# Criss-cross attention on one core: split weights behind the first block, and a ring of 26 slots in the last image

### What is the reference?

```python
q = einsum('oc,bchw->bohw', Wq, x) + bq
k = einsum('oc,bchw->bohw', Wk, x) + bk
v = einsum('oc,bchw->bohw', Wv, x) + bv
e_h = einsum('bchw,bcgw->bhwg', q, k)        # along a column, diagonal masked
e_h = where(eye, -inf, e_h)
e_w = einsum('bchw,bchv->bhwv', q, k)        # along a row
attn = softmax(concatenate([e_h, e_w], -1), -1)
out_h = einsum('bcgw,bhwg->bchw', v, attn[..., :H])
out_w = einsum('bchv,bhwv->bchw', v, attn[..., H:])
out = gamma[0] * (out_h + out_w) + x
```

### Which lines change?

At the start, gamma, the weights of keys and queries and the first block are loaded first, and the values' weights follow in four slices, each split as it lands (the product with gamma is part of the split). TensorE begins block 0 with keys and queries. In the last image the ring has 26 slots, the 14 new ones in buffers that are not used any more. The bursts come every 24 units and have 24 matmuls instead of every 16 with 16; the 24 narrow matmuls before the sums are gone, one of the two after each turned chunk of columns too, and ScalarE makes all copies of turned columns.

```diff
+    DEEP = SLOTS + KT + 2 + 6 + 2
+    LAST = (B - 1) * UNITS
-    BUSY_SUMS, BUSY_NARROW, BUSY_JOIN, BUSY_ROWS, BUSY_COLS = 24, 24, 16, 1, 2
-    BUSY_UNITS = 16
+    BUSY_SUMS, BUSY_JOIN, BUSY_ROWS, BUSY_COLS = 24, 16, 1, 1
+    BUSY_UNITS = 24
...
+        def slot_of(m):
+            return m % SLOTS if m < LAST else (m - LAST) % DEEP
...
-            sp.dma_start(wv_raw, wv_t.rearrange("(t p) o -> p t o", p=P)).then_inc(params_in, 16)
-            sp.dma_start(wkq_raw, wkq_t.rearrange("(t p) o -> p t o", p=P)).then_inc(params_in, 16)
-            sp.dma_start(gamma[:, :], gamma_d).then_inc(params_in, 16)
...
+            sp.dma_start(gamma[:, :], gamma_d).then_inc(gamma_in, 16)
+            sp.dma_start(wkq_raw, wkq_t.rearrange("(t p) o -> p t o", p=P)).then_inc(wkq_in, 16)
             load_x(sp, 0)
+            for k in range(KT):
+                sp.dma_start(wv_raw[:, k, :], wv_t[k * P:(k + 1) * P, :]).then_inc(wv_in[k], 16)
...
-                for m in range(HALF, AHEAD):
+                ahead = AHEAD if more else DEEP - 1
+                for m in range(HALF, ahead):
                     load_values(first + m)
...
-            for n in range(NB):
+            block_steps(0, 2 * V_STEPS, STEPS)
+            block_steps(0, 0, 2 * V_STEPS)
+            for n in range(1, NB):
                 block(n)
...
                     keep_busy(BUSY_SUMS)
-                    keep_busy(BUSY_NARROW, W)
...
             def keep_cols(b, c):                       # ScalarE
-                act.wait_ge(p_col_turned[1], b * NCH + c + 1)
+                for p in range(2):
+                    if p == 1 or b + 1 == B:
+                        act.wait_ge(p_col_turned[p], b * NCH + c + 1)
...
             split(0)                                   # ScalarE
+            act.wait_ge(gamma_in, 16)
+            for k in range(KT):
+                act.wait_ge(wv_in[k], 16)
+                nc.scalar.activation(w_hi[:, k, :], wv_raw[:, k, :], ACT.Copy,
+                                     scale=gamma[:, 0:1]).then_inc(hi_split, 1)
...
             split(0)                                   # VectorE
+            for k in range(KT):
+                dve.wait_ge(wv_in[k], 16)
+                dve.wait_ge(hi_split, k + 2)
+                nc.vector.scalar_tensor_tensor(w_lo[:, k, :], wv_raw[:, k, :], gamma[:, 0:1],
+                                               w_hi[:, k, :].bitcast(F32), ALU.mult,
+                                               ALU.subtract).then_inc(lo_split, 1)
...
                 for c in range(NCH):
-                    keep_cols(b, c)
+                    if b + 1 < B:
+                        keep_cols(b, c)
```

More of the change, by code:

```diff
@@ L101, in cross_attention @@
         v_out = [sb(f"v_out{t}", [P, C]) for t in range(2)]
+        flat_block = [t[0:H, 2 * j:2 * j + 2, :].rearrange("p t n -> p (t n)")
+                      for t in (x_in[0], x_hi[0].bitcast(F32), x_lo[0].bitcast(F32)) for j in range(2)]
+        spare = ([w_lo[0:H, k, :].bitcast(F32) for k in range(KT)]
+                 + [t[0:H, :, :].bitcast(F32).rearrange("p t o -> p (t o)") for t in (kq_hi, kq_lo)]
+                 + flat_block + [t[0:H, :] for t in v_out])
         max_row = sb("max_row", [W, H])
@@ L118, in ring, with loads_of @@
                 part = ring_a[0:H, s * R * P:(s + 1) * R * P]
+            elif s < SLOTS:
+                part = ring_b[0:H, (s - SPLIT) * R * P:(s - SPLIT + 1) * R * P].bitcast(F32)
             else:
-                part = ring_b[0:H, (s - SPLIT) * R * P:(s - SPLIT + 1) * R * P].bitcast(F32)
+                part = spare[s - SLOTS]
             return part.rearrange("p (r c) -> p r c", r=R)
+        def slot_of(m):
+            return m % SLOTS if m < LAST else (m - LAST) % DEEP
+        def loads_of(m):
+            if m < LAST:
+                return m // SLOTS + 1
+            return (LAST // SLOTS if slot_of(m) < SLOTS else 0) + (m - LAST) // DEEP + 1
         def k_rows(p):
@@ L146, in cross_attention @@
         V_BANK, KQ_BANK, ROW_BANK, COL_BANK = 0, 2, 4, 6
-        params_in = sem("params_in")
-        wv_scaled = sem("wv_scaled")
+        gamma_in = sem("gamma_in")
+        wkq_in = sem("wkq_in")
+        wv_in = [sem(f"wv_in{k}") for k in range(KT)]
+        small_in = sem("small_in")
         hi_split = sem("hi_split")
@@ L184, in cross_attention @@
         p_col_kept = [sem(f"p_col_kept{p}") for p in range(2)]
-        v_in = [sem(f"v_in{s}") for s in range(SLOTS)]
+        v_in = [sem(f"v_in{s}") for s in range(DEEP)]
         att_mm = sem("att_mm")
@@ L267, in load_values @@
                 rows, u = divmod(u, NU)
-                s = m % SLOTS
-                if m >= SLOTS:
+                s = slot_of(m)
+                if m >= LAST + DEEP:
+                    sp.wait_ge(att_mm, m - DEEP + 1)
+                elif m >= LAST + SLOTS:
+                    sp.wait_ge(x_lo_done, B * NB)
+                    sp.wait_ge(v_mm[1], B * NB)
+                    sp.wait_ge(kq_mm, B * NB)
+                elif m >= LAST:
+                    sp.wait_ge(att_mm, LAST)
+                elif m >= SLOTS:
                     sp.wait_ge(att_mm, m - SLOTS + 1)
@@ L286, in store_y @@
                              sum_of(b, ct)[:, r * YR:(r + 1) * YR, :]).then_inc(out_stored[r], 16)
-            sp.dma_start(wv_raw, wv_t.rearrange("(t p) o -> p t o", p=P)).then_inc(params_in, 16)
-            sp.dma_start(wkq_raw, wkq_t.rearrange("(t p) o -> p t o", p=P)).then_inc(params_in, 16)
-            sp.dma_start(gamma[:, :], gamma_d).then_inc(params_in, 16)
[L291 to L294, removed]
+            sp.dma_start(gamma[:, :], gamma_d).then_inc(gamma_in, 16)
+            sp.dma_start(wkq_raw, wkq_t.rearrange("(t p) o -> p t o", p=P)).then_inc(wkq_in, 16)
             load_x(sp, 0)
+            for k in range(KT):
+                sp.dma_start(wv_raw[:, k, :], wv_t[k * P:(k + 1) * P, :]).then_inc(wv_in[k], 16)
+            sp.dma_start(bkq[:, :], bias_kq).then_inc(small_in, 16)
+            sp.dma_start(bv[:, :], bv_d).then_inc(small_in, 16)
             load_x(sp, 1)
+            sp.dma_start(ident[:, :], ident_d).then_inc(small_in, 16)
+            sp.dma_start(diag[:, :], diag_d).then_inc(small_in, 16)
             for n in range(NB):
@@ L300, in _ @@
                 if n == 3:
-                    sp.wait_ge(lo_split, 2)
+                    sp.wait_ge(lo_split, 1 + KT)
                 if 3 <= n < 3 + NY:
@@ L343, in _ @@
                     rows, u = divmod(u, NU)
-                    if k + AHEAD < UNITS:
-                        load_values(first + k + AHEAD)
+                    if k + ahead < UNITS:
+                        load_values(first + k + ahead)
                     r, rest = divmod(u, YR // R)
@@ L367, in _ @@
         def _(pe):
-            pe.wait_ge(params_in, 7 * 16)
-            pe.wait_ge(hi_split, 2)
-            pe.wait_ge(lo_split, 2)
             def block_steps(n, first, last):
@@ L377, in block_steps @@
                     k, term = divmod(i, 3)
-                    if j == 0:
+                    if j == first:
                         pe.wait_ge(x_hi_done, n + 1)
@@ L383, in block_steps @@
                             pe.wait_ge(v_kept[t], n)
+                        if n == 0 and t == 0 and term == 0:
+                            pe.wait_ge(hi_split, k + 2)
+                            pe.wait_ge(lo_split, k + 2)
                         v, w = ((x_hi, w_hi), (x_hi, w_lo), (x_lo, w_hi))[term]
@@ L391, in block_steps @@
                             pe.wait_ge(kq_kept, max(n - 1, 0))
+                        if n == 0 and i == 0:
+                            pe.wait_ge(hi_split, 1)
+                            pe.wait_ge(lo_split, 1)
                         w, v = ((kq_hi, x_hi), (kq_hi, x_lo), (kq_lo, x_hi))[term]
@@ L461, in attend @@
             def attend(m, rows, u):
-                s, bank = m % SLOTS, ROW_BANK + m % 4
+                s, bank = slot_of(m), ROW_BANK + m % 4
                 a = e_row if rows else e_col
-                pe.wait_ge(v_in[s], (m // SLOTS + 1) * 16)
+                pe.wait_ge(v_in[s], loads_of(m) * 16)
                 pe.wait_ge(att_kept, max(m - 3, 0))
@@ L469, in attend, with keep_busy @@
                 mm.then_inc(att_mm, 1)
-            def keep_busy(count, width=C):
+            def keep_busy(count):
                 pe.wait_ge(v_kept[0], B * NB)
                 for _ in range(count):
-                    nc.tensor.matmul(ps[:, V_BANK, 0:width], w_hi[:, 0, 0:P], w_hi[:, 0, 0:width],
-                                     start=True, stop=True)
-            for n in range(NB):
+                    nc.tensor.matmul(ps[:, V_BANK, 0:C], w_hi[:, 0, 0:P], w_hi[:, 0, :], start=True, stop=True)
+            block_steps(0, 2 * V_STEPS, STEPS)
+            block_steps(0, 0, 2 * V_STEPS)
+            for n in range(1, NB):
                 block(n)
+            pe.wait_ge(small_in, 4 * 16)
             for b in range(B):
@@ L528, in _ @@
         def _(act):
```

(27 more changed lines are left out.)

### What does the profiler show before the change?

One profiled execution on the slowest core, in us unless ns is written; L12 is line 12 of the kernel. 1 busy time (PEld: TensorE's weight loads), 2 busy tenths in 40 slices (PEclk: granted clock), 3 DMA queues, 4 the chain that ended last, 5 costly groups with the idle time before them and its releaser, 6 DMA issues.

```text
span 3912.9 us, 68607 instructions
## 1 busy us (share of the span) xinstructions
PE 3854.7 (99%) x27588; PEld 3551.4 (91%) x27588; DVE 2088.1 (53%) x3220; ACT 1117.3 (29%) x1827; POOL 593.3 (15%) x492
## 2 busy tenths in 40 slices
PE   8999999999999999999999999999999999998899
PEld 7888999989999899998999999998999989997798
DVE  2247544674446744466444754457544674446644
ACT  2245211451114511154111631126211352114200
POOL 0025000340004300061000700016000340004100
PEclk9999999999999999999999999999999999999899
DMA  6546699867997589975999759996599866997399
GB/s 183 168 119 204 183 315 319 243 213 223 308 304 241 182 256 307 299 255 164 274 303 323 236 154 285 313 330 200 163 302 326 269 211 198 316 313 254 93 300 273
DMA packets 1002374, 970.70 MB, mean 248 GB/s; under 512 B 55760, under 2 KB 822352, under 8 KB 1002064
## 3 DMA queue, kind: packets, MB, share of 16 engines
q1 hardware_dynamic: 928672, 893.44, 76.8%
q10 hardware_dynamic: 73392, 72.88, 6.1%
HBM read 634.76 MB, written 331.35 MB: 247 GB/s over the span
## 4 chain that ended last, share of the span: by engine, by line
PE 96%; DMA 1%; ACT 1%; POOL 1%; DVE 0%; SPq 0%; issue 0%; POOLq 0%; DVEq 0%; ACTq 0%
PE ps L385 40%; PE ps L467 34%; PE ps L393 11%; PE ps L421 3%; PE ps L432 3%; PE ps L457 2%; PE ps L447 2%; PE ps L475 1%; DMA ring_a<-values 1%; POOL e_row L838 0%; POOL e_col L838 0%; DMA values<-v_out 0%; ACT ring_a L576 0%; ACT e_row L596 0%; ACT ring_a L581 0%
## 5 line engine op out<-in xcount | busy, mean ns | idle before, releaser
L385 PE MATMUL ps<-w_hi,x_hi 128*128 128x512 f32 x1712 | 689.4, 403 | 15.3 <-DVE x_lo L668 15.3
L678 DVE COPY v_out<-ps 128x512 f32<-128x512 f32 x288 | 198.5, 689 | 906.1 <-PE ps L385 704.7
L385 PE MATMUL ps<-w_hi,x_lo 128*128 128x512 f32 x1712 | 673.4, 393 | 0.0
L385 PE MATMUL ps<-w_lo,x_hi 128*128 128x512 f32 x1712 | 671.5, 392 | 0.0
L544 ACT ACTIVATE v_out<-ps 128x512 f32<-128x512 f32 x288 | 171.2, 595 | 1545.7 <-PE ps L385 927.8
L752 DVE SCALAR_TENSOR_TENSOR sums<-ps,gamma_bv,sums 128x384 f32<-128x384 f32 x768 | 460.7, 615 | 281.1 <-PE ps L467 281.1
L749 DVE TENSOR_TENSOR sums<-ps,sums 128x384 f32<-128x384 f32 x768 | 420.5, 556 | 279.5 <-PE ps L467 276.3
L467 PE MATMUL ps<-e_row,ring_a 96*128 96x96 f32 x4096 | 489.6, 279 | 4.1 <-DMA ring_a<-values 2.4
L467 PEld LDWEIGHTS ps<-e_row,ring_a 96*128 96x128 f32 x4096 | 480.5, 196 | 5.5 <-DMA ring_a<-values 3.3
L467 PE MATMUL ps<-e_col,ring_a 96*128 96x96 f32 x4096 | 475.9, 275 | 0.0
L467 PEld LDWEIGHTS ps<-e_col,ring_a 96*128 96x128 f32 x4096 | 468.4, 192 | 0.6
(11 more groups left out here) (71 smaller groups left out, 5547.6 us busy)
## 6 DMA issues: line engine op xcount, KB each, us to landing
ring_a<-values SPq DMA_DIRECT2D x1024, 192.0 KB, 6.3
values<-v_out SPq DMA_DIRECT2D x576, 256.0 KB, 4.0
sums<-x_dram SPq DMA_DIRECT2D x384, 384.0 KB, 7.5
out_dram<-sums SPq DMA_DIRECT2D x384, 384.0 KB, 5.7
ring_b<-values SPq DMA_DIRECT2D x512, 192.0 KB, 6.4
x_in<-x_dram ACTq DMA_DIRECT2D x139, 512.0 KB, 7.5
x_in<-x_dram SPq DMA_DIRECT2D x75, 512.0 KB, 4.6
ring_a<-x_dram SPq DMA_DIRECT2D x74, 512.0 KB, 4.8
```

The lines of the kernel that those rows point to most:

```text
L385: mm = nc.tensor.matmul(ps[:, V_BANK + t, 0:C], v[p][:, k, t * P:(t + 1) * P], w[:, k, :], start=(i == 0), stop=(i == V_STEPS - 1))
L678: nc.vector.tensor_copy(v_out[1][:, :], ps[:, V_BANK + 1, 0:C]).then_inc(v_kept[1], 1)
```

### What were the times without the change?

| what | us |
|---|---|
| median of 3 runs | 3919.61 (3910.95 to 3924.44) |
| the profiled execution | 3915.46 |
| its span in the profile | 3912.9 |
| TensorE busy in it | 3854.7 (99%) |
| VectorE busy | 2088.1 (53%) |
| ScalarE busy | 1117.3 (29%) |
| TensorE's waits put down to another engine or a DMA, the longest | 28.2, 15.3 |

### What was expected?

TensorE was taken to bound the kernel, so time saved at the start or in the last image comes off the end: 5.5 + 6 + 15 = 26.5 us, giving 3893 us; predicted 3894 us, between 3883 and 3912.

### Faster or slower?

Change in run time: -0.78%.

The changed kernel takes 3891.54 us (median of 4 runs, 3883.69 to 3898.97) against 3921.89 us before (4 runs, 3910.95 to 3924.44): a ratio of 0.9922, 95% interval 0.9897 to 0.9947. The profiled execution took 3883.69 us, the fastest of its four; its span is 3881.8 us, 31.1 us shorter than that of before.

A forecast was written before the change was run, and what follows sets the result against it.

The forecast's parts named there:

- the slots: Last image's units: 14 further slots, loaded while the DMA idles, cover about 15 us more of shortage; 15 of 18 us gained.
- The start: Kernel's start: first block's load moved up, landing at 6 us, keys and queries begin near 9 to 10 us; 5.5 us gained.
- Sums and turning: Last image before the units: no wait of about 2 us after the sums, turned chunks start earlier; 6 us gained in all.
- The rival that did not come: Last image's units: clock falls late in each of 8 gaps between bursts, 56 us added, 3964 us; chance of slower 0.08.
- The lesser rival: Last image's units: one stall stays and gives 9 us back; no chance of its own given.

### Why was the prediction right?

The forecast was 3894 us and the time 3891.54 us; the gain was put at 26.5 us, and it was 30.4 us between the medians (31.1 between the profiled spans). Between the profiled executions all three terms came out above their forecast (17.6, 6.8 and 9.0 us for 15, 5.5 and 6), and 2.7 us went the other way in a stretch that was not in the sum.

**The main cause: 26 slots instead of 12 in the last image.** The units there (each loads four rows or columns of values and multiplies them) have nothing beside them. The forecast took 15 us for the slots, because in the kernel before the values came late twice and the clock halved both times. With the ring alone put into the kernel before, the median fell by 17.0 us (ratio 0.9955, interval 0.9940 to 0.9969) and the units from 233.7 to 216.8 us. With 12 slots put back into the changed kernel the units took 245.0 us, and the ratio to the kernel before was 0.9976 (0.9957 to 0.9995) instead of 0.992. Bursts (matmuls whose result nobody reads) of 16 every 16 units in place of 24 every 24 made no difference that the runs can show once the slots were there: ratio 0.9921 (0.9888 to 0.9954), units 222.2 us. Not the spacing of the bursts, then, but the 14 units more that lie ready when the slow loads begin: TensorE uses a unit in 1.12 us with its share of the bursts, so by this estimate they cover about 16 us of shortage. Most of what is saved is clock, not waiting: the waits on values in the last image's units came to 3.7 us in the kernel before, of the 17 to 18 us gained, and with 12 slots put back they came to 4.2 us, with units 29 us longer than 216. There the clock stayed at half until the next burst ran, once for over 20 us of units.

The step was right in its mechanism. Its size, 15 of 18 us, was 17.6 us in the changed kernel's first trace and 12 us in its second (units 216.1 and 221.7 us), and 9.4 to 11.5 us in the traces of the changed kernel with bursts of 16, with the old start or with the old turning put back; with the ring alone, which the timed runs confirm, 17. All these are read against one trace of the kernel before. The spread comes from one stall near the end of the third block of 128 channels, which all six traces with 26 slots have. In one it cost 0.23 us of waiting and nothing of the clock, in another TensorE stood still for 2.2 us of 6 us and the clock fell to 0.77 over them. That 15 lies close to the first trace is in part luck: it was the fastest of the four runs.

**The start: 5.5 us forecast, 6.8 us measured.** Keys and queries of the first block no longer wait for the values' weights. The block landed at 5.7 us, near the estimated 6, and the two splits took 1.06 and 1.23 us. The forecast then began the matmuls at 9 to 10 us; they began at 8.13, since the second split starts about when the first one ends and nothing else was in its way. This term was mis-sized by a margin that no row asked for: 6 + 1.1 + 1.2 us is 8.3, not 9 to 10. That it reaches the end was right: with the old start put back TensorE was 7.6 us late at 310 us and still 6.4 us late at 3600 us, and the median rose by 6.2 us (intervals overlap).

**Sums and turning: 6 us forecast, 9.0 us measured.** Of the three terms this was the most mis-sized beside the first trace, and two of its steps were misread. The forecast said that a turned chunk of probabilities would stay at 2 us, by ScalarE's four copies of 0.48 us. ScalarE did not hold TensorE up: a chunk now takes 0.66 + 0.26 + 0.66 + 0.27 = 1.85 us of matmuls without a gap. One burst matmul fewer (0.23 us) in each of twelve chunks is 2.7 us, and it was left out of the sum. And TensorE had not stood still for 5 us behind VectorE's scales, but for 2.9 us, by the waits of the kernel before (total us, times, longest); the rest of those 5 us was chunks being turned.

```profile
PE ps L457 <- DVE e_col L740: 2.9, 1, 2.9
```

What the wait cost beyond that was the clock: the turned pieces behind it took up to 1.28 us instead of 0.66, about 1.8 us in all. These three, 7.4 us, make up the 7.1 us from the turned sums to the units, to within half a microsecond. At the sums, where the 24 narrow matmuls had made TensorE late, 1.9 us went, as forecast (about 2). With the old sums and turning put back the stretch took 71.9 us instead of 63.2; the time rose by 3.2 us only, within its uncertainty, so how much of the 9 us reaches the end in an average run stays open.

**What was not in the sum.** Between the start and the last maxima some 3290 us pass in which the change does nothing, yet they vary from 3290.2 to 3306.2 us over eight traces, for short waits, most of them on transfers, and the clock's fall after some of them (9 us of both in the kernel before, 25 in the longest). In the changed kernel's profile the middle took 2.7 us off the gain, and 2.0 of them are such waits and clock. A spread of 15 us between the runs of one kernel (3883.69 to 3898.97 us) fits this and the last stall.

**The rival that did not come.** The clock was to fall in each of the 21.4 us between bursts, for 56 us. In the changed kernel's trace it stayed at 1.00 in every window of 6 us from 3636 to 3876 us. The energies, which had held 1.00 without a burst, were the right row to judge it by. What units alone did not do in any trace is bring the clock back once it had fallen.

**The lesser rival came in part.** One stall was to stay and give 9 us back. It stayed in all six traces with 26 slots, and against the 215.7 us that units and bursts need at full clock it cost at most 0.4 and 1.1 us in two of them and 6.0 to 8.6 us in the other four. In the first trace its cost happened to be the least.

### What carries over to other kernels?

Where transfers and TensorE are nearly balanced over a stage but not within it, load ahead as deep as the memory that has come free allows, in the time when the DMA engines idle: what counts is the total shortage of the slow stretch against the units that lie ready. Price a stall on TensorE by the clock that it loses, not by its own length: here that was the time to the next burst and some 2 to 5 us of it, at half speed. And before a pace is put down to one engine, add up both sides of the handshake: here TensorE's own matmuls, not the copies, set the length of a chunk.

### What did the runs show of the hardware?

A short wait costs several times its length. In the trace with 12 slots one wait of 1.27 us was followed by a granted clock of 0.50, the lower level of 1.2 GHz, for the next 6 us and more. Behind another stall, windows of 6 us held 30 instructions of units instead of the 56 at full clock, until a burst came more than 20 us later. The Trainium skill, "TensorE: Matmul & The Clock Gate", Part 1, describes a gate that has these two levels and goes to the lower one when TensorE has been idle. For long idleness this trace agrees: 0.50 while it waited for the sums. Here single waits of 1.27 us, and once of 0.60 us, were enough as well, while one of 0.67 us in the kernel before and 0.23 us in the changed kernel left the clock at 1.00: the length of a wait alone did not decide it.

Matmuls that hold the clock need not bring it back. The units alone held 1.00 for 21.4 us between bursts, but in each of the ten falls in the last image's units the clock stayed at 0.50 through all units that followed and rose only 2 to 5 us into the next burst.

The full DMA engines do not always bring the same rate. In the units of the changed kernel a share of 1.14 went with 252 GB/s and one of 1.05 with 405 GB/s. By the source and the order of loads, the first are the times in which values of rows are loaded (four pieces of 512 bytes for a partition), the second those in which columns are (one piece of 2 KB). The Trainium skill, "DMA: Bandwidth & Descriptors", Specifications, gives 512 bytes as enough for the full rate of a transfer. The rows here do not look like that, but loads of the input ran beside the first and stores of the output beside the second, and no run took this apart.
